# Merging the context deviations, the weight stage and the mixing stage of the first cross attention

### What is the reference?

```
x = x + L0_attn(layernorm(x))
x = x + L0_xattn(layernorm(x), ctx, ctx)          # 8 heads of 128
# inside L0_xattn:
f_q, f_k = (layer_norm(t, ln_g, ln_b) @ w_in.T for t in (q, k))    # per head
q_flat = (f_q - f_q.mean(-1)).reshape(H, -1, D)
feat_corr = einsum('hnd,hne->hde', q_flat, q_flat) / q_flat.shape[1]
decorr_scale = exp(-5 * norm(feat_corr * (1 - eye)) / (D * D))     # per head
feats = concatenate([f_q.mean((1, 2)), f_k.mean((1, 2))], -1)
h1 = relu(layer_norm(feats @ wp_w1.T + wp_b1, wp_ln_g, wp_ln_b))
weights = softmax(h1 @ wp_w2.T + wp_b2)           # the three mixing weights of a head
```

### Which lines change?

The three loads of the cross attention's weights move from the load stage's block into the attention's block. In the attention, GpSimd normalises the tokens in VectorE's place. The block for the scales, the weight stage and the mixing stage become one block. In it only the upper half of the symmetric Gram matrix is summed (258 and 130 columns for 258 and 258), and the missing quarter is turned from the other; the context's sums are made by adding tiles on VectorE (20) and GpSimd (12) in place of TensorE products; ScalarE copies, scales and centres the weights; the rank-one products for the centring change; the features come from two rows of sums; and the up weights are turned later, between the correlations and around the mixing weights.

```diff
@@ -208,9 +208,6 @@
                 for n in range(early.CONTEXT):
                     sp.dma_start(early.context[:, n * part:(n + 1) * part, :],
                                  tokens[:, n * part:(n + 1) * part, :]).then_inc(early.s_context[n], 16)
-                sp.dma_start(early.w_nat[:], rows(x0["w_in"])).then_inc(early.s_cross, 16)
-                sp.dma_start(early.wo_nat[:], rows(x0["w_out"])).then_inc(early.s_cross, 16)
-                sp.dma_start(early.out_bias[:], broadcast_row(x0["b_out"])).then_inc(early.s_cross, 16)
...
@@ -452,6 +449,9 @@
         with nc.Block() as block:
             @block.sync
             def _(sp):
+                sp.dma_start(early.w_nat[:], rows(x0["w_in"])).then_inc(early.s_cross, 16)
+                sp.dma_start(early.wo_nat[:], rows(x0["w_out"])).then_inc(early.s_cross, 16)
+                sp.dma_start(early.out_bias[:], broadcast_row(x0["b_out"])).then_inc(early.s_cross, 16)
                 for n in range(CLEARS):
...
+            @block.gpsimd
+            def _(pool):
+                for b in range(BATCH):
+                    wait_past(pool, s_xTp, b - 1)
+                    for t in range(TPB):
+                        tile = TPB * b + t
+                        last = pool.tensor_scalar(xn[:, b % 2, t, :], sh.x[:, tile, :], sh.stats[:, tile, 0:1], sh.rstd[:, tile:tile + 1],
+                                                  ALU.subtract, ALU.mult)
+                    last.then_inc(s_xn, 1)
...
-                    normalise(b + 3, 1 - p)
                     theta(b + 1, 1 - p)
                     if isinstance(b, int) and b == 1:
...
-        l0_cross_weights(nc, sh, bank, early)
-        l0_cross_mixing(nc, sh, bank, early, w1, b1, g1, be1, w2, b2, w_up, up_rows)
+        l0_cross_front(nc, sh, bank, early, w1, b1, g1, be1, w2, b2, w_up, up_rows)
...
+            @block.gpsimd
+            def _(pool):
+                step = Steps(pool, s_pool)
+                pool.wait_ge(s_crstd, 1)
+                for t in range(ON_DVE, TILES):
+                    out = c_sum[:, 1, :] if t == ON_DVE else c_part[:]
+                    step.then(pool.tensor_scalar(out, context[:, t, :], c_stats[:, t, 0:1], c_rstd[:, t:t + 1], ALU.subtract, ALU.mult))
+                    if t > ON_DVE:
+                        step.then(pool.tensor_tensor(c_sum[:, 1, :], c_sum[:, 1, :], c_part[:], ALU.add))
+                pool.tensor_scalar(c_sum[:, 1, :], c_sum[:, 1, :], 1.0, None, ALU.mult).then_inc(s_pooled, 1)
...
+                def other_weights():
+                    pe.wait_ge(s_wide, KC)
+                    pe.wait_ge(s_scaled, 2 * KC)
+                    for half in range(2):
+                        for k in range(KC):
+                            last = pe.matmul(bank[2 + half][:], b_wide[:, k, :], raw[:, k, half * 512:(half + 1) * 512], start=k == 0,
+                                             stop=k == KC - 1)
+                        last.then_inc(s_fbp, 1)
+                    for h in range(XH):
+                        for m in range(KC):
+                            last = pe.transpose(bank[4 + h // 2][:, h % 2 * DIM + m * P:h % 2 * DIM + (m + 1) * P],
+                                                wo_nat[:, m, h * P:(h + 1) * P], sh.ident[:])
+                        if h % 2 == 1:
+                            last.then_inc(s_wop, 1)
...
                     for t in range(TPB):
                         a, z = first and t == 0, last and t == TPB - 1
...
+                        pe.matmul(bank[0][:, 0:DIM + 2], xn[:, r, t, 0:P], xn[:, r, t, :], start=a, stop=z)
+                        ins = pe.matmul(bank[1][:, 0:P + 2], xn[:, r, t, P:2 * P], xn[:, r, t, P:DIM + 2], start=a, stop=z)
                     ins.then_inc(s_acc, 1)
...
+                over_batches(pe, batch, other_weights)
+                pe.wait_ge(s_pooled, 1)
+                pe.wait_ge(s_csum, ON_DVE)
+                pe.wait_ge(s_wo, 4)
                 for m in range(KC):
+                    for i in range(2):
+                        last = pe.matmul(c_cols[:, m:m + 1], c_sum[:, i, m * P:(m + 1) * P], sh.ones[:, 0:1], start=i == 0, stop=i == 1)
+                last.then_inc(s_cp, 1)
+                pe.wait_ge(s_sums, 1)
+                pe.wait_ge(s_fb, 2)
+                for half in range(2):
+                    for k in range(KC):
+                        last = pe.matmul(bank[2 + half][0:2, :], sums[:, k, :], wgT[:, k, half * 512:(half + 1) * 512], start=k == 0,
+                                         stop=k == KC - 1)
+                last.then_inc(s_rp, 1)
+                pe.wait_ge(s_gram, 2)
+                pe.transpose(gram_block, gram[:, 0, P:2 * P], sh.ident[:]).then_inc(s_gp, 1)
+                pe.wait_ge(s_wc, 1)
...
+                rows_of_y(1, bank[0:2])
+                pe.wait_ge(s_rows, 2)
                 for h in range(XH):
...
+                rows_of_y(0, bank[6:8])
...
+                    last = pe.matmul(h1_ps, feats[:, j, :], w1T[:, j, :], start=j == 0, stop=j == 1)
+                last.then_inc(s_h1p, 1)
+                pe.wait_ge(s_y, 2)
+                pe.wait_ge(s_rrow, 1)
+                for half in range(2):
+                    for h in range(HALF * half, HALF * (half + 1)):
+                        o = bank[half][:, h % HALF * P:(h % HALF + 1) * P]
+                        cols = slice(h * P, (h + 1) * P)
+                        for k in range(KC):
+                            pe.matmul(o, wcT[:, k, cols], y[:, k, cols], start=k == 0, stop=False)
+                        last = pe.matmul(o, bc[0:1, cols], rrow[0:1, cols], start=False, stop=True)
+                    last.then_inc(s_corrp, 1)
+                    up.turn(pe, half)
+                pe.wait_ge(s_h1n, 1)
+                pe.transpose(h1T_ps, h1[:], sh.ident[0:XH, 0:XH]).then_inc(s_htp, 1)
+                pe.wait_ge(s_ht, 1)
                 pe.wait_ge(s_col, 16)
...
+                pe.matmul(logits_ps, h1T[:], w2T[:], start=True, stop=True).then_inc(s_lp, 1)
+                pe.wait_ge(s_sq, 2)
+                pe.matmul(frob_ps, sh.ones[:], fsq[:], start=True, stop=True).then_inc(s_frob, 1)
+                up.turn(pe, 2)
+                pe.wait_ge(s_diag, 1)
+                pe.matmul(ww_ps, place[:, 0:P], wts[:, 2:3], start=True, stop=True)
+                pe.matmul(wide_ps, sh.ones[0:XH, :], diag[:].rearrange("p a h -> p (a h)"), start=True,
+                          stop=True).then_inc(s_wide_ps, 1)
+                up.turn(pe, 3)
...
+                def turned(n):
+                    k, part = n // 2, slice(n % 2 * 512, (n % 2 + 1) * 512)
+                    act.wait_ge(s_turned, n + 1)
+                    act.copy(raw[:, k, part], bank[2 + n][:]).then_inc(s_raw, 1)
+                    act.activation(wgT[:, k, part], bank[2 + n][:], ACT.Copy, scale=g_col[:, k:k + 1]).then_inc(s_scaled, 1)
...
+                    act.copy(fbias[:, half * 512:(half + 1) * 512], bank[2 + half][:]).then_inc(s_fb, 1)
+                for n in range(4):
+                    act.wait_ge(s_wop, n + 1)
+                    act.copy(woT[:, 2 * n:2 * n + 2, :].rearrange("p h d -> p (h d)"), bank[4 + n][:]).then_inc(s_wo, 1)
+                act.wait_ge(s_wm, 1)
+                for k in range(KC):
+                    for h in range(XH):
+                        cols = slice(h * HD, (h + 1) * HD)
+                        last = act.activation(wcT[:, k, cols], wgT[:, k, cols], ACT.Identity, bias=wmean[:, k, h:h + 1])
+                last.then_inc(s_wc, 1)
+                act.wait_ge(s_bm, 1)
+                for h in range(XH):
+                    cols = slice(h * HD, (h + 1) * HD)
+                    last = act.activation(bc[:, cols], fbias[:, cols], ACT.Identity, bias=bmean[:, h:h + 1])
+                last.then_inc(s_bc, 1)
+                act.wait_ge(s_scaled, 2 * KC)
                 act.copy(wg[0][:], wgT[:]).then_inc(s_high, 1)
...
+                def rows_up(e):
                     up.take(act, e, upT[e])
                     up.store(act, e, upT[e], up_rows, s_up_rows)
...
+                act.wait_ge(s_hvar, 1)
+                act.activation(hstd[:], hstd[:], ACT.Sqrt).then_inc(s_hstd, 1)
+                squares(0)
+                rows_up(0)
+                squares(1)
+                rows_up(1)
+                act.wait_ge(s_frob, 1)
+                act.activation(decorr[:], frob_ps, ACT.Sqrt).then_inc(s_dec, 1)
+                act.wait_ge(s_dec, 1)
+                act.activation(decorr[:], decorr[:], ACT.Exp, scale=-5.0 / (HD * HD)).then_inc(s_dec, 1)
+                act.wait_ge(s_lmax, 1)
+                act.activation(expo[:], logits[:], ACT.Exp, bias=lmax[:], accum_out=esum[:]).then_inc(s_exp, 1)
+                rows_up(2)
+                rows_up(3)
                 act.wait_ge(s_up_rows, 16 * AHEAD)
...
+                def add_context(t):
+                    dve.wait_ge(s_csum, t)
```

(167 more changed lines are left out.)

234 lines of the change are left out of this document (95 added, 139 removed).

### What does the profiler show before the change?

The page is one execution under the profiler, slowest core; times in us unless marked ns, Lnnn a source line. Parts: engine busy times, 40 slices in busy tenths (PEclk is TensorE's granted clock), DMA queues, the critical chain, the costliest instruction groups (busy, mean ns, idle before and its releaser), DMA issues. The chain is left out here.

```text
span 2927.0 us, 59819 instructions
## 1 busy us (share of the span) xinstructions
PE 2545.8 (87%) x19892; PEld 2129.8 (73%) x19892; DVE 2100.9 (72%) x4640; ACT 1432.0 (49%) x3363; POOL 994.8 (34%) x1528
## 2 busy tenths in 40 slices
PE   6979699999966899999679999999996969996583
PEld 5757588888865899999568888888885946664231
DVE  5874589899836677777568888888875657774664
ACT  3521233433432777777455556565653546664041
POOL 0000344544510211111155555555533004443266
PEclk8989699999987899999889999999998979998586
DMA  8002000000056766666300000000000742220845
GB/s 305 0 31 87 0 1 0 0 0 0 0 183 227 260 224 223 222 215 218 104 15 14 10 15 7 14 9 13 8 1 28 239 125 86 82 86 13 268 139 169
DMA packets 156637, 266.67 MB, mean 91 GB/s; under 512 B 20944, under 2 KB 130464, under 8 KB 143200
## 3 DMA queue, kind: packets, MB, share of 16 engines
q1 hardware_dynamic: 140400, 215.91, 21.7%
q0 software_dynamic: 11168, 31.21, 3.6%
q10 hardware_dynamic: 4944, 17.96, 1.5%
HBM read 191.85 MB, written 73.17 MB: 91 GB/s over the span
## 5 line engine op out<-in xcount | busy, mean ns | idle before, releaser
L1619 ACT ACTIVATE a_prob<-a_s_ps,a_ntop 128x256 f32<-128x256 f32 x512 | 235.7, 473 | 304.3 <-DVE a_ntop L1704 304.2
L1672 POOL TENSOR_TENSOR a_prob<-a_prob,a_rden 128x1024 f32<-128x1024 f32 x128 | 242.6, 1895 | 302.3 <-DVE a_rden L1709 302.3
L2307 ACT ACTIVATE x1a_prob<-x1a_st_ps,x1a_mask_now 128x512 f32<-128x512 f32 x256 | 162.2, 686 | 92.0 <-PE x1a_st_ps L2226 90.6
L3098 POOL DMA_INDIRECT e0x_xg<-token_rows,e_order x78 | 75.0, 962 | 385.6 <-PE e0x_t_ps L3145 343.4
L1197 ACT ACTIVATE x0b_sq<-x0b_f 128x1024 f32<-128x1024 f32 x64 | 67.9, 1061 | 281.9 <-DVE x0b_f L1271 281.8
L2382 DVE TENSOR_REDUCE x1a_top<-x1a_s_ps 128x4 f32<-128x1024 f32 x128 | 154.8, 1221 | 67.3 <-PE x1a_s_ps L2210 65.4
L1704 DVE TENSOR_REDUCE a_ntop<-a_s_ps 128x4 f32<-128x1024 f32 x128 | 156.1, 1219 | 38.9 <-PE a_s_ps L1542 38.8
L68 PE MATMUL e0x_up_ps<-e0x_xT_high,e0x_up_w_high 128*128 128x256 f32 x624 | 180.6, 289 | 1.3 <-DVE e0x_up_w_low L3222 1.3
L68 PE MATMUL e0x_up_ps<-e0x_xT_high,e0x_up_w_low 128*128 128x256 f32 x624 | 177.7, 285 | 0.0
L68 PE MATMUL e0x_up_ps<-e0x_xT_low,e0x_up_w_high 128*128 128x256 f32 x624 | 177.5, 284 | 0.0
L68 PE MATMUL e0x_y_ps<-e0x_down_w_high,e0x_hT_high 128*128 128x256 f32 x624 | 176.6, 283 | 0.0
(11 more groups left out here) (632 smaller groups left out, 8705.1 us busy)
## 6 DMA issues: line engine op xcount, KB each, us to landing
e0x_up_raw<-up_rows SPq DMA_DIRECT2D x39, 1024.0 KB, 4.8
e0x_down_raw<-down_rows SPq DMA_DIRECT2D x39, 1024.0 KB, 5.3
x_qk<-head_rows SPq DMA_DIRECT2D x384, 64.0 KB
head_rows<-x1p_rows_out SPq DMA_DIRECT2D x32, 512.0 KB, 4.0
e1w_ew<-in_L_ffn_expert_w_dram SPq DMA_DIRECT2D x8, 2048.0 KB, 18.0
sorted_tokens<-zeros SPq DMA_DIRECT2D x10, 1024.0 KB, 19.3
sorted_results<-e0x_y SPq DMA_DIRECT2D x39, 256.0 KB, 2.1
down_rows<-e0w_downT ACTq DMA_DIRECT2D x8, 1024.0 KB, 6.8
```

The lines of the kernel that those rows point to most:

```text
L1619: last = act.activation(prob[:, h % RING, n, t, :], s_ps[:, n, t * SEQ:(t + 1) * SEQ], ACT.Exp, bias=ntop[:, h % RING, n, t:t + 1], accum_ ...
L1672: last = pool.tensor_tensor(p, p, scale_of, ALU.mult)
L2307: last = act.activation(prob[:, c % 2, j, 2 * (h % 2):2 * (h % 2) + 2, :], st_ps[:, :, j * SEQ:(j + 1) * SEQ], ACT.Exp, bias=mask_now[:, p ...
```

### How long did it take before?

| what | us |
|---|---|
| profiled execution, its own time | 2928.67 |
| its span in the trace | 2927.0 |
| load stage, until SyncE has issued its last load | about 30.4 |
| first attention, first and last VectorE work | 30.87 to 187.1 |
| scales of the tokens (norm_scales) | 187.9 to 191.5 |
| weight stage | 192.0 to 204.0 |
| mixing stage | 204.4 to 311.0 |
| TensorE busy in the stretch 221 to 265 us (44 us), granted clock | 41.96, 1.00 |
| TensorE busy in the stretch 265 to 320 us (55 us), granted clock | 43.67, 0.64 |

### What did the forecast say?

It took two places to matter: the start, and the stretch from the first attention's end to the mixing stage's end. Gains of 5.5 + 26 + 3, about 35 us, gave 2895 us, range 2880 to 2907.

### What happened to the run time?

The kernel now needs 1.2% less time.

The changed kernel takes 2894.55 us (median of 4 runs, 2892.23 to 2898.54). The kernel before took 2929.74 us beside it (2924.99 to 2931.91), so the ratio is 0.9881, 95% interval 0.9867 to 0.9894: about 35 us less. The profiled execution took 2895.89 us, with a span of 2894.2 us.

A forecast was written before the change was run, and what follows sets the result against it.

The forecast's parts named there:

- The start: Load stage: the cross attention's load issues move behind the block change, so the first attention starts about 5.5 us earlier.
- The attention: First attention: normalisation goes to GpSimd, but VectorE had idle time before its theta work, so nothing is counted.
- The Gram part: Merged stage: first product near 193 us, tiles at 0.74 us, end near 226 us instead of 252.8: 26 us less.
- The tail: From the Gram's end to the last coefficient: 58 us becomes 54 to 56, a gain of 3 us.
- a tail at the full clock: Possible extra after the Gram's end, outside the sum: could give 8 us more.
- the late turns and stores end the block: End of the merged stage: up-weight turns come late, and the last one's store, about 7 us, ends the block.
- Nothing lost behind the stage: Stages after mixing: unstated assumption; the sum of about 35 us contains no loss there.
- The forecast's other side: Late up-weight work, slow-clock Gram eating 30 us or more, and GpSimd slowing VectorE: 2937 us; chance of slower 0.02.

The follow-up runs named there:

- 64 memsets: The changed kernel with 64 one-column memsets added to VectorE's program where it waits for TensorE, before its copy of the turned Gram block: 2884.24 us, ratio 0.9827.
- 22 memsets: The changed kernel with 22 one-column memsets added to VectorE's program where it waits for TensorE, before its copy of the turned Gram block: 2885.53 us, ratio 0.9860.

### Why was the prediction right, and which of its terms were not?

The forecast of 2895 us was met (2894.55 us, for 2929.74 before), but that it was met so closely is luck: two errors, of 13 and 15 us, cancelled. The parts that the change touches gained 48 us where 35 were forecast, and code behind them that was thought unaffected lost 15 us. The main cause of the gain is the merged stage, 123.6 to 84.4 us in the traces, and in it the Gram part (64.9 to 34.6 us).

- **The start** (5.5 us, from SyncE still issuing loads when all others were done): right. With the loads moved alone, TensorE's first tokens came 5.6 us earlier.
- **The attention** (nothing counted for moving the normalisation to GpSimd, because VectorE "had idle time before its theta work", the operation written `a_th`): this reading failed. In the kernel before such idle time stands in the first turns (0.94 us at 61.65 us). In the steady turns VectorE went from the normalisation straight into theta, as the timeline of before shows:

```profile
104.47 0.74 DVE L577 TENSOR_SCALAR a_xn<-x_resident,x_stats,x_rstd 128x256 f32 x2
105.12 0.87 DVE L592 TENSOR_SCALAR a_th<-a_s_ps,a_v 128x256 f32<-128x256 f32 x2
```

  With the normalisation on GpSimd alone the same place shows a wait for ScalarE in most turns:

```profile
105.36 0.88 DVE L595 TENSOR_SCALAR a_th<-a_s_ps,a_v 128x256 f32<-128x256 f32 x2 [0.64 <-ACT a_t L544]
```

  A turn took 8.3 us there for 8.8 before. So VectorE was the limit, and the move won 2.1 us alone (2.8 us in the changed kernel), after paying for GpSimd's slow first tiles (1.2 us each).
- **The Gram part** (26 us, from an earlier first product and cheaper tiles): right in mechanism, 4 us too small. It won 30.3 us. A tile took 0.66 us, not 0.74; the first product came 5.5 us into the stage, as forecast (about 5). With the full matrix summed again a tile took 0.88 us, so TensorE's columns do set the pace. From the traces the start is worth 7.6 us (18.4 us into the stage before and 5.5 after, less the 5.3 us of the bias products and turns that now lie between the batches) and the tiles the rest, about 6 of it by the halving. Of the stage's edits only the halving and the place of the turns were run by themselves: how much the context's sums in place of TensorE's products, ScalarE's copies and the merging itself bring, each for itself, is not shown.
- **The tail** (3 us): mis-sized. From the Gram's end to the batches' start it took 49.8 us for 58.7, so 8.9 us less. The forecast named this case (a tail at the full clock, 8 us more). The granted clock over it was 0.85 where it had been 0.73: most of the correlation products ran at 0.71 us a head, while the kernel before had its last four at 1.0 to 1.2 us and its feature products, 11.7 us that now are gone, at a granted clock of 0.50. That the late turns and stores end the block was right: 8.2 us of idle time, which went to 0.5 us when two of the turns were moved ahead of the Gram part's end and the other two between the correlations.
- **Nothing lost behind the stage** (not said, but assumed by the sum): this is the step that failed. Moving the normalisation out of VectorE's program made it 23 instructions shorter ahead of the second attention (20 with the other edits), and there the loop's four jumps back began to cost 2.1 to 2.3 us each. The stage grew from 799.4 to 806.9 us. Shown three ways: the normalisation moved alone gives the same stops (807.9 us, the kernel slower by 0.26%); that kernel with 23 idle instructions has none (799.5 us, and the kernel is level with the one before, ratio 0.9994); and the changed kernel with 22 has none either (799.6 us, 2885.5 us in all). A mere change of timing does not do it: with the up weights turned earlier and the program's length kept, all four stops stayed. The Trainium skill, "Runtime: NRT & Kernel Launch", section "Instruction fetch mechanics", says that a taken branch whose target is outside the two blocks held forces a fetch before the engine goes on. The trace agrees in this: one stop for each of the four jumps back, a block on its way in each stop, and 19 more blocks fetched in that stage. It does not show how many blocks VectorE holds, and where the page gives blocks of 16 KiB, this queue moved blocks of 8 KB; which boundary decides is open.
- **The rest of the loss** is not the change's as far as the runs show. It is 7 us in the trace, more than half of it in the second cross attention. That took 346.6 to 347.3 us in six traces and 349.7 to 350.2 us in five, among them two kernels in which nothing was merged; the windows show a granted clock of 0.94 in the short case and 0.92 or 0.93 in the long one. These lines are its window before and after (us, busy time of TensorE, its weight loads, VectorE, ScalarE and GpSimd, granted clock, share of the DMA engines, GB/s):

```profile
2362.00:2709.30 347.30, 299.82 (x3198) 208.18 (x3194) 238.17 (x608) 213.71 (x401) 121.67 (x336) 0.94 0.25 72
```
```profile
2325.10:2675.30 350.20, 304.15 (x3196) 210.61 (x3194) 238.34 (x608) 213.92 (x401) 121.68 (x336) 0.92 0.24 71
```

  The gate and sorting took 115.6 to 122.6 us over the traces, in no order with the edits. What sets either is open.

The forecast's other side, 30 us eaten by late turns, a Gram part at the slow clock and GpSimd slowing VectorE in the attention, did not come: 28 tiles ran at the full clock in 18.5 us, the late turns cost 8.2 us, and the attention got shorter.

### What carries over to other kernels?

When an edit changes how many instructions an engine has ahead of a long loop, compare every later stage, not only the edited one: here a gain of 48 us came out as 33 in the traces, and some twenty useless instructions in an idle wait brought back 7. Judge whether an engine has slack from one steady turn of its timeline, not from its idle time over the stage. And look where work that is interleaved to fill gaps ends: here its last store held the block 8.2 us past the last result. Moving it ahead is no full gain either, since it then delays the result: the stage got only 2.7 us shorter by that alone.

### What did the runs show of the hardware?

- A jump back of VectorE's loop costs either nothing visible or 2.1 to 2.3 us, by where the loop lies: it stopped with 1334 and 1337 instructions ahead, not with 1357, 1359 and 1401. The blocks of the instruction queue that moved more are 8 KB (79 blocks, 0.64 MB).
- TensorE's clock fell in the middle of a run of products with a stationary operand of two columns, behind an idle time of 1.33 us: eight of them took 5.29 us in the changed kernel, at a granted clock of 0.68, and with 64 memsets too. With 22 memsets, behind the same 1.33 us, they took 3.59 us at the full clock, and 3.59 or 3.60 us in the four versions that waited 0.25 us. What made the difference is open.
- GpSimd took 1.2 us for the normalisation of a 128x256 tile, and two of VectorE's tiles took 1.25 us for 0.73 at times when GpSimd was busy beside it (183.77 us). Whether the one causes the other was not tried.
